# Expert rows sorted by scatters, expert outputs scattered to token order, plain reads at the end

### Which function is being tuned?

```python
def layer1(x):                      # x: 2048 x 1024 for one core, after layer 0
    xn = layernorm(x)
    # scan branch
    lam = sigmoid(exp(log_lambda))
    h[t] = lam * h[t-1] + (1 - lam) * (xn[t] @ b_w.T + b_b)
    attn = h @ c_w.T + c_b
    # routed experts: 16 experts, 4 per token, out of 2 of 4 groups
    weights, indices = gate(xn, gate_w)
    c[t, indices[t]] = weights[t]
    a[t, e] = silu(xn[t] @ w1[e]) * (xn[t] @ w3[e])
    y[t] = sum_e c[t, e] * (a[t, e] @ w2[e])
    # shared expert
    z = silu(xn @ ws1) * (xn @ ws3) @ ws2
    return x + attn + y + z
```

### Which lines change?

In layer 1, `sort_rows` writes each token's normalised row to the four places of its experts in a sorted copy (`xsd`), by 64 scatters, and 15 more fill places that no token has with zeros; expert blocks then read `xsd` by plain reads (`rows_in`), with four buffers instead of eight. `rows_out` scatters each expert block's 128 rows to token order in `yd` (slot, token), with `sidx`, which drops the rows of padding; the output blocks read four rows per token by one plain read of 1 MB on ScalarE's queue, into eight buffers instead of six. The lane order `SEQ` begins 0, 1, 0, 1, so that only two lanes' weights are fetched before the first block. Six base blocks (`KEPT`) stay on chip and come first in the end (`ORDER`). The add of `cb` moves from GpSimd to VectorE. The loops of layer 0 take 24 more of the 96 cast pieces. Two of the shared expert's products on VectorE stand between the last scans, and `ash` is laid out by blocks of tokens.

```diff
+SEQ = [0, 1, 0, 1] + [0, 1, 2, 3] * 18 + [2, 3, 2]
+BLK = [ln * LROWS + SEQ[:n].count(ln) for n, ln in enumerate(SEQ)]
+LAST = {n: max((m for m in range(n) if SEQ[m] == SEQ[n]), default=None) for n in range(NB)}
+LAST_OF = [max(n for n in range(NB) if SEQ[n] == ln) for ln in range(4)]
+XSLOT = [0, 1, 2, 3, 4, 5, 6, 7, 0, 1, 2, 3, 6, 7, 1, 0]
+KEPT = (1, 3, 5, 7, 9, 11)
+ORDER = KEPT + (0, 2, 4, 6, 8, 10, 12, 13, 14, 15)
+NEXT = {m: n for n, m in LAST.items() if m is not None}
...
+    yd = dram("yd", [4 * T, D], BF16)
+    xsd = dram("xsd", [LANES * LROWS * 128, D], BF16)
...
+        kx = [sb(f"kx{i}", (199.25, 201.25, 193.5)[i], 1024) for i in range(3)]
+        cw = [sb(f"cws{j}", (179, 56)[j], 4096) for j in range(2)]
...
-        xg = [sb(f"xg{i}", 24 + 2 * i if i < 4 else 144 + 2 * i, 1024) for i in range(8)]
...
+        xg = [sb(f"xg{i}", (199.25, 201.25, 24, 26)[i], 1024) for i in range(4)]
...
-        ye = [sb(f"ye{i}", 122 + 2 * i, 1024) for i in range(3)]
...
-        rw = [[sb(f"rw{i}_{j}", (128 + 8 * i if i < 3 else 8 + 8 * i) + 2 * j, 1024) for j in range(4)] for i in range(6)]
...
+        ye = [sb(f"ye{i}", 122 + 2 * i if i < 3 else 193.5, 1024) for i in range(4)]
...
+        rw = [sb(f"rw{i}", (96, 104, 112, 136, 144, 152, 160, 168)[i], 4096) for i in range(8)]
+        bt_at = {blk: 32 + 4 * (blk // 2) for blk in KEPT}
+        bt_at.update({0: 0, 2: 4, 4: 8, 6: 12, 8: 16, 10: 20, 12: 128, 13: 132, 14: 187.5, 15: 24})
+        bt = [sb(f"bt{i}", bt_at[i], 1024, F32) for i in range(16)]
...
+                def kx_load(blk):
+                    i = blk % 3
+                    if blk >= 3:
+                        e.wait_ge(kxs[i].s, kxs[i].at(blk - 3, 3))
+                    kxl[i].up(e.dma_start(out=kx[i][:, :], in_=xn1d[blk * 128:(blk + 1) * 128, :]), blk)
+
                 def xz_load(blk):
-                    i = blk % 8
-                    if blk >= 8:
-                        e.wait_ge(bss[i].s, bss[i].at(blk - 8))
+                    i = XSLOT[blk]
                     xzl[i].up(e.dma_start(out=xz[i][:, :], in_=x1d[blk * 128:(blk + 1) * 128, :]), blk)
 
+                def rows_in(n):
+                    b = BLK[n]
+                    xgl[n % 4].up(e.dma_start(out=xg[n % 4][:, :], in_=xsd[b * 128:(b + 1) * 128, :]), n)
+
+                def bt_load(blk):
+                    e.wait_ge(*stored(blk))
+                    btl[blk].up(e.dma_start(out=bt[blk][:, :], in_=based[blk * 128:(blk + 1) * 128, :]), blk)
+
+                for i in range(2):
+                    e.wait_ge(xns[i].s, xns[i].at(14 + i))
+                for blk in range(3):
+                    kx_load(blk)
                 e.wait_ge(dv.s, dv.at("scan", 7))
                 for blk in range(4):
                     xz_load(blk)
-                e.wait_ge(pe.s, pe.at("inv"))
-                for blk in range(4, 8):
-                    xz_load(blk)
+                for blk in range(3, 16):
+                    kx_load(blk)
+                e.wait_ge(pe.s, pe.at("sh3", 31))
+                xz_load(4)
+                xz_load(5)
+                e.wait_ge(dv.s, dv.at("tables"))
+                xz_load(6)
+                xz_load(7)
+                free = {1: (None, 9), 2: (0, 8), 3: (None, 11), 4: (2, 10), 7: (None, 13), 8: (6, 12), 9: (None, 14), 10: (8, 15)}
                 for blk in range(16):
                     e.wait_ge(dv.s, dv.at("base", blk, 1))
-                    bss[blk % 8].up(e.dma_start(out=based[blk * 128:(blk + 1) * 128, :], in_=xz[blk % 8][:, :]), blk)
-                    if 1 <= blk and blk + 7 < 16:
-                        xz_load(blk + 7)
-
-                def bt_load(blk):
-                    btl[blk].up(e.dma_start(out=bt[blk][:, :], in_=based[blk * 128:(blk + 1) * 128, :]), blk)
-
-                for i in range(8):
-                    e.wait_ge(bss[i].s, bss[i].at(8 + i))
-                for n in range(NB):
-                    b = n % LANES * LROWS + n // LANES
-                    e.wait_ge(ac.s, ac.at("ye", n))
-                    e.wait_ge(dv.s, dv.at("ye", n))
-                    yds[n % 3].up(e.dma_start(out=yd[b * 128:(b + 1) * 128, :], in_=ye[n % 3][:, :]), n)
-                    if n in (40, 44, 48, 52, 56):
-                        bt_load((n - 40) // 4)
-                    if NB - 4 <= n < NB - 1:
-                        for blk in range(4 * (n - NB) + 21, min(4 * (n - NB) + 25, 16)):
-                            bt_load(blk)
-                for blk in range(16):
-                    e.wait_ge(dv.s, dv.at("out", blk, 1))
+                    if blk not in KEPT:
+                        i = XSLOT[blk]
+                        bss[i].up(e.dma_start(out=based[blk * 128:(blk + 1) * 128, :], in_=xz[i][:, :]), blk)
+                    if blk in free:
+                        old, new = free[blk]
+                        if old is not None:
+                            e.wait_ge(*stored(old))
+                        xz_load(new)
+                    if blk == 11:
+                        e.wait_ge(xps.s, xps.at(14))
+                        for i in range(3):
+                            e.wait_ge(kxs[i].s, kxs[i].at(13 + (i + 2) % 3, 3))
+                        rows_in(0)
+                        rows_in(1)
+                    if blk == 13:
+                        e.wait_ge(*stored(4))
+                        rows_in(2)
+                        rows_in(3)
+                for n in range(4, NB):
+                    e.wait_ge(pe.s, pe.at("xgt", n - 4))
+                    rows_in(n)
+                for ln in range(2):
+                    e.wait_ge(ac.s, ac.at("ye", LAST_OF[ln]))
+                    e.wait_ge(dv.s, dv.at("ye", LAST_OF[ln]))
+                    for blk in ((0, 2, 4, 6, 8, 10), (12, 13))[ln]:
+                        bt_load(blk)
+                e.wait_ge(pe.s, pe.at("y", NB - 1))
+                bt_load(14)
+                bt_load(15)
+                for i, blk in enumerate(ORDER):
+                    e.wait_ge(dv.s, dv.at("out", i, 1))
                     ots.up(e.dma_start(out=out[blk * 128:(blk + 1) * 128, :], in_=bt[blk][:, :]), blk)
...
-                            if fc % 2:
+                            if fc % 2 or fc >= 16:
                                 cast_expert(done)
                                 done += 1
                         else:
-                            cast_expert(done)
-                            done += 1
+                            for _ in range(1 + fc % 2):
+                                cast_expert(done)
+                                done += 1
...
-                while done < len(pieces) - 10:
+                while done < len(pieces):
                     cast_expert(done)
                     done += 1
                 e.wait_ge(dv.s, dv.at("scan", 7))
                 for j in range(4):
                     cast_load(s2l, ws2[:, j * 2048:(j + 1) * 2048], dI["ws2"][:, j * 2048:(j + 1) * 2048], j)
-                while done < len(pieces):
-                    cast_expert(done)
-                    done += 1
 
...
-                        e.wait_ge(pe.s, pe.at("h3", n - LANES))
+                    ln = SEQ[n]
+                    if LAST[n] is not None:
+                        e.wait_ge(pe.s, pe.at("h3", LAST[n]))
...
+                    if LAST[n] is not None:
+                        e.wait_ge(pe.s, pe.at("y", LAST[n]))
...
+                def rows_out(n):
+
+                    b = BLK[n]
+                    e.wait_ge(ac.s, ac.at("ye", n))
+                    e.wait_ge(dv.s, dv.at("ye", n))
+                    yds[n % 4].up(e.indirect_dma_start(
+                        out=yd[:, :], out_offset=bass.IndirectOffsetOnAxis(ap=sidx[:, b:b + 1], axis=0),
+                        in_=ye[n % 4][:, :], in_offset=None, bounds_check=last_slot, oob_is_err=False), n)
+
...
+                def sort_rows(j):
+                    if j >= 64:
+                        xps.up(e.indirect_dma_start(
+                            out=xsd[:, :], out_offset=bass.IndirectOffsetOnAxis(ap=padx[:, j - 64:j - 63], axis=0),
+                            in_=zrow[:, :], in_offset=None), j - 64)
+                        return
+                    blk, k = j // 4, j % 4
+                    if k == 0:
+                        e.wait_ge(kxl[blk % 3].s, kxl[blk % 3].at(blk))
+                    kxs[blk % 3].up(e.indirect_dma_start(
+                        out=xsd[:, :], out_offset=bass.IndirectOffsetOnAxis(ap=gidx[:, j:j + 1], axis=0),
+                        in_=kx[blk % 3][:, :], in_offset=None), blk, k)
+
+                po.up(e.memset(zrow[:, :], 0.0), "zrow")
+                e.wait_ge(dv.s, dv.at("pads"))
+                e.wait_ge(po.s, po.at("zrow"))
+                done = 0
+                for m in range(2, 32):
+                    e.wait_ge(pe.s, pe.at("sh1", m))
+                    for _ in range(2):
+                        sort_rows(done)
+                        done += 1
```

(181 more changed lines are left out.)

107 lines of the change are left out of this document (46 added, 61 removed), and 2 rows, old and new, of the table _SHAPES.

### Where does the old version spend its time?

One profiled execution on the slowest core, in us unless ns is written; L12 is line 12 of the kernel. 1 busy time (PEld: TensorE's weight loads), 2 busy tenths in 40 slices (PEclk: granted clock), 3 DMA queues, 4 the chain that ended last, 5 costly groups with the idle time before them and its releaser, 6 DMA issues.

```text
span 1934.3 us, 28776 instructions; the slowest of 8 cores (1896.4 to 1934.3 us)
## 1 busy us (share of the span) xinstructions
PE 1813.0 (94%) x9351; PEld 865.8 (45%) x9533; DVE 898.1 (46%) x1637; ACT 413.5 (21%) x638; POOL 523.7 (27%) x646
## 2 busy tenths in 40 slices
PE   5989999999999999999999989987899999999758
PEld 2534444444444444444444434433455555555323
DVE  5375555555523455555522685532344444444112
ACT  4542222222111222222200421100122222222000
POOL 1124121111100011111100220054555554553363
PEclk9999999999999999999999999999999999999979
DMA  9882588787777578888597999699676686673776
GB/s 233 165 224 112 116 132 127 117 130 114 127 175 166 108 120 123 121 122 124 81 199 160 154 133 134 74 313 315 226 216 207 176 302 194 158 253 107 251 217 215
DMA packets 121854, 325.87 MB, mean 168 GB/s; under 512 B 37808, under 2 KB 38192, under 8 KB 116464
## 3 DMA queue, kind: packets, MB, share of 16 engines
q0 software_dynamic: 76960, 216.45, 58.3%
q1 hardware_dynamic: 42448, 103.38, 15.7%
q10 hardware_dynamic: 2304, 4.20, 0.7%
HBM read 567.00 MB, written 112.98 MB: 352 GB/s over the span
## 4 chain that ended last, share of the span: by engine, by line
PE 81%; DMA 5%; DVE 4%; another core or an unknown queue 4%; issue 3%; ACT 1%; SPq 0%; POOL 0%; DVEq 0%; ACTq 0%; POOLq 0%
PE ps L1459 74%; DMA based<-xz 3%; PE ps L1463 3%; PE ps L1889 2%; DMA xt<-x 1%; PE ps L1913 1%; DVE ht L1189 1%; DMA xz<-x1d 0%; PE ps L1737 0%; DMA w13s<-w13d,widx 0%; DVE bt L1453 0%; PE ps L1472 0%; DVE hs L970 0%; DVE lnst L865 0%
## 5 line engine op out<-in xcount | busy, mean ns | idle before, releaser
L1459 PE MATMUL ps<-xta,strm 128*128 128x512 bf16 x2007 | 480.0, 379 | 3.2 <-DVE xt L993 1.1
L1459 PEld LDWEIGHTS ps<-xta,strm 128*128 128x128 bf16 x2048 | 200.2, 98 | 242.3 <-issue 1.5
L1459 PE MATMUL ps<-w13s,xgt 128*128 128x512 bf16 x1237 | 297.0, 383 | 7.1 <-DMA w13s<-w13d,widx 4.3
L1111 DVE TENSOR_TENSOR qt<-ps,wbc 128x512 bf16<-128x512 f32 x256 | 177.1, 692 | 195.3 <-PE ps L1463 148.2
L765 ACT ACTIVATE sil<-ps 128x512 bf16<-128x512 f32 x256 | 152.9, 597 | 450.0 <-PE ps L1463 249.1
L1459 PE MATMUL ps<-wds,act 128*128 128x512 bf16 x998 | 225.0, 379 | 1.4
L494 POOL DMA_DIRECT2D strm<-strm x128 | 68.1, 539 | 528.1 <-PE ps L1459 509.4
L1459 PEld LDWEIGHTS ps<-w13s,xgt 128*128 128x128 bf16 x1264 | 117.7, 98 | 121.2 <-issue 10.5
L1459 PE MATMUL ps<-w2s,aet 128*128 128x512 bf16 x606 | 147.9, 379 | 3.7 <-DVE aet L1444 1.6
L1459 PEld LDWEIGHTS ps<-wds,act 128*128 128x128 bf16 x1024 | 98.9, 98 | 115.2
L1116 DVE TENSOR_TENSOR mt<-qt,sil 128x512 bf16<-128x512 bf16 x256 | 109.0, 426 | 63.7 <-DVE qt L1111 33.6
(11 more groups left out here) (243 smaller groups left out, 1959.0 us busy)
## 6 DMA issues: line engine op xcount, KB each, us to landing
strm<-strm POOLq DMA_DIRECT2D x128, 304.0 KB, 6.4
w13d<-w POOLq DMA_DIRECT2D x64, 512.0 KB, 9.7
yd<-ye SPq DMA_DIRECT2D x79, 256.0 KB
w2d<-w POOLq DMA_DIRECT2D x32, 512.0 KB, 65.7
xt<-x SPq DMA_DIRECT2D x22, 512.0 KB, 19.4
xf<-xad SPq DMA_DIRECT2D x16, 512.0 KB, 5.5
wds<-wd POOLq DMA_DIRECT2D x32, 256.0 KB, 8.1
x1d<-xf SPq DMA_DIRECT2D x16, 512.0 KB, 4.7
```

Of the source, the lines that this page charges most:

```text
L1111: dv.up(e.tensor_tensor(qt[s][:, :], PS[2 + b][:, :], wbc[s][:, t], OP.mult), f"q{s + 1}", u, g)
L1459: return e.matmul(dst, lhsT, rhs, start=start, stop=stop)
```

### How long did it take before?

| what | before |
|---|---|
| median of 3 runs | 1945.06 us (1940.91 to 1958.61) |
| the profiled execution | 1935.93 us |
| its span on the slowest core (core 2) | 1934.3 us |
| spans of the cores | 1896.4 to 1934.3 us |
| TensorE busy | 1813.0 us (94%), 9351 matmuls |
| VectorE busy | 898.1 us (46%) |
| GpSimd busy | 523.7 us (27%) |
| moved by DMA | 325.87 MB, mean 168 GB/s |
| chain that ended last | TensorE 81%, DMA 5%, VectorE 4%, another core or an unknown queue 4% |

### What was predicted before the run?

The prediction took TensorE to bound the kernel nearly everywhere, with gains to be had in one hole and at the end. Its terms, 18 + 28 + 3 - 6 = 43, took 1945 to 1902 us, range 1874 to 1937.

### Did it help?

New time over old: 1.0168, so slower.

The change made the kernel slower: the ratio of its times to those of the kernel before is 1.0168, 95% interval 1.0108 to 1.0227, some 33 us. Runs that are over 1.5% longer than the fastest of their kernel, most of them with the cores of one die at a lower granted clock, are left out here and in the experiments: of the changed kernel four of six (2022.61 to 2253.58 us). The ratio rests on the two others, 1973.72 and 1980.52 us, against a median of 1944.22 us of the kernel before on the same chip.

What follows compares the result with a forecast made beforehand.

Steps and rivals of the forecast that it cites:

- 6 us for late streams: Loops of layer 0: half a cast piece more per second-loop step makes DMA share about 1.0, costing 6 us.
- 18 of 26 us back: Shared experts' second product and turn to routed experts, 1250 to 1400 us: 18 of 26 us regained.
- The end: From 1800 to 1934 us, plain reads in eight buffers shorten 134 us to about 106, 28 less.
- bound of 95 us of DMA time and 10 us besides: At the end: unchanged bytes need 95 us of DMA, plus some 10 us for last scatter and store.
- The 3 us before the shared expert: Gap at 1100 to 1150 us, DMA at 1.01: earlier casts take some 3 us from it.
- The rival named: Casts overfill DMA, streams cost 30 us, hole stays, end gives 15: about 1960 us; slower given 0.09.

### Why was the prediction wrong?

The forecast was 1902 us, from a gain of 18 us at the turn to the experts, 28 us at the end, 3 us before the shared expert, and a cost of 6 us for late weight streams. Measured was 1.0168 times the time before, about 1977 us.

**The main cause is the cost of the 24 more cast pieces in the loops of layer 0.** It was put at 6 us and is 63.7 us (747.0 to 810.7 us on core 3). With this part of the change alone, in the kernel before, the time was 1.0274 times that of before, some 53 us more, with 35.2 us of waits for streams on core 3. The step of the prediction that failed is the term "6 us for late streams". The share that it stood on came out as reckoned, about 1.0 by bytes and 1.01 measured; what was wrong was to take a share of 1.0 as just enough. In the second loop the DMA engines moved 125 GB/s at 1.01, against 117 at 0.83 before, 7% more where the steps asked for 23% more; the streams landed 11.9 instead of 6.4 us after their issue, and TensorE issued 16% fewer matmuls in 250 us (976 for 1160). The busy share did not tell how much room was left: with all casts put back, core 3 showed 0.98 in the same window with the same 1160 matmuls as the kernel before at 0.83 (core 2 0.99, the other six 0.79 to 0.83). A third of the loss in that window, 12.4 of 39.7 us, goes with the granted clock, 0.95 in the mean, which was 0.50 behind the five longest of its eleven waits (2.99 to 4.78 us); the forecast had no such term. Spreading the extra pieces in halves over all steps left 50.0 us of waits for streams (43.2 in the change), so it is the amount and not the burst.

**The casts could not simply be put back, because the sorting needs their place.** The prediction had no term for the time of the scatters. Scatters and casts stand in one queue of GpSimd. With all casts back and all else as changed, the ratio was 1.0203, no better: the loops were whole again (750.1 us), but the first scatters took 91.7 us to land behind the casts, against 3.2 us later, the loads that SyncE issues behind them came late, and the turn (the base products, up to the first expert product) took 140.8 us. With 16 of the 24 back, the ratio was 1.0157. With the casts back and the sorting undone, the loops took 747.4 us, the turn 60.3, and the ratio was 1.002. Measured against the kernel before, the casts alone made 1.0274, all the rest without them 1.0203, both together 1.0168: each part costs by itself, and the two costs do not add up. So the extra casts cost some 54 to 70 us in the loops, by core, with the sorting or without it, and behind the loops they cost as much once the sorting follows them. That this must be so in any order of the queues is not shown.

**The turn, 18 us of gain, gave none.** It took 72.4 us instead of 68.4 on core 3 (on all cores 69.1 to 76.9 instead of 67.8 to 70.9), and the expert stage, which was to stay as it was, took 14.3 us more. The step "18 of 26 us back" had two faults. The 26 us are TensorE's idle time from 1250 to 1400 us on core 2, 23 us on core 3, and there only 9.3 us lay in the turn (busy 59.14 of 68.40 us); the rest lay in the first expert blocks. And it left out what came into the same stretch: the last 19 scatters, beside residual loads, base stores and weights, at a DMA share of 0.99. Without the sorting the turn gave 8.1 us (68.4 to 60.3), which is nearly all that was in it. In the expert stage GpSimd stood 23.09 us at a wait for base stores, with the fetch that TensorE needed behind it; with that wait moved to block 3, TensorE's wait for weights early in the expert stage was 7.0 us instead of 20.0, and the ratio 1.0146.

**The end was right in its mechanism and too small on one die.** It was to bring 28 us and brought 39.3 on core 3 (130.6 to 91.3 us), and 5 to 13 us on the cores of the other die, which had waited less before. The bytes stayed, as was said (27.6 and 26.5 MB on core 3). But the bound of 95 us of DMA time and 10 us besides was too long: the plain reads ran at 291 GB/s and a share of 0.90, where the gathers had 212 GB/s at 0.68, and TensorE set the pace at 5.42 us a block.

**The 3 us before the shared expert came on some cores, and not from the casts.** The stage of the shared expert took 3.2 to 3.6 us less on cores 4 to 7, and between 2.3 less and 4.6 more on cores 0 to 3. With the casts moved alone it took 0.7 to 5.6 us more than before, at an idle DMA; with the casts back and the sorting undone it took 2.1 to 4.0 us less on all eight cores. So the gain fits the new order of VectorE's products, which all kernels with a gain have, and not the room on the DMA engines; that order alone was not run.

**The rival named was right in two of its three parts.** It put the streams late by a tenth for 30 us, gave no gain at the turn, and 15 us at the end, 1960 us in all. The loops lost twice its 30 us, the turn gave nothing, and the end gave more than it said. A time more than 1% over that of before, as measured, had been given a chance of 0.09.

Open is why the kernel without sorting needs 6.6 us a block on core 3 and 5.85 on core 5, and so whether both can be had. On cores 0 to 3 the sorting, by taking the row gather from GpSimd, keeps the expert stage at 484 to 498 us where gather and scatter together cost 511 to 547; on cores 4 to 7 it takes nothing off (487 to 496 against 492 to 496).

### What carries over to other kernels?

Background transfers that hide in the time of one stage are not free to be moved: before adding them to another, see how late that stage's streams may land, and count the granted clock that TensorE loses after the longer of its waits besides the waits. All of an engine's DMA issues share one order, in its program and in its queue; a new transfer on which the critical path depends inherits everything ahead of it, so put in the sum what stands before it there. A copy made ahead of time (a sort, a layout) is paid in the stage that makes it, so price that stage first and the consumer afterwards.

### What did the runs show of the hardware that was not expected?

- A stretch of casting DMA looks slow in the profile's bytes: in 1100 to 1245 us of the kernel with all casts back, core 7's DMA was nearly always busy (q0 at 95.6%) and moved 126 GB/s, where plain reads and stores at the end of the changed kernel moved 300 GB/s at a share of 0.94. The bytes listed are those written in bfloat16. If all of it had been casts, the float32 read for them would be twice that, 252 GB/s, an estimate, and nearer to the 300 of the plain transfers.
- While GpSimd issued scatters one after another, a transfer on another queue was hardly held up (`kx` loads 3.2 us), but with 16 of the 24 pieces back core 3's TensorE had 27.2 us of gaps that the profile calls "issue", the longest 9.8 us, at a DMA share near 0.6. Such gaps, 18.7 to 35.2 us in all, stood on each of cores 0 to 3 in the shared expert and on none of cores 4 to 7. The cause is open.
- The two dies differ: before, the output stage took 127.1 to 130.9 us on cores 0 to 3 and 100.1 to 102.9 on cores 4 to 7; cores 3 and 5 had 2.7 and 6.7 us of waits for gathered rows, and core 3 alone 34.1 us of waits for the output add. With plain reads these two took 91.3 and 90.2 us. The Trainium skill, page "DMA: Bandwidth & Descriptors", section "Issuing engines are not separate DMA queues", says that transfers from all issuing engines run on the same 16 DMA engines; the trace agrees in that at core 3's turn GpSimd's queue (scatters and weights) made up 52.2% of the engines' time and SyncE's (residual loads, base stores, sorted rows) 46.9%, together the share of 0.99.
